# A fused early-fusion block on one core: the first pairs laid out anew, and new hand-written orders for all five engines

## The chip, the cores and the metric

The kernel runs on one core of a Trainium2 chip. Its time is the device time of that core in microseconds (us), taken over several runs; lower is better. TensorE (PE) multiplies and transposes, VectorE (DVE) and ScalarE (ACT) work element by element, GpSimd (POOL) does small tensor work and issues indirect DMAs, SyncE (SP) issues most other DMAs.

## The reference

64 images and 128 text tokens for each become a sequence of 324 tokens of 192 channels, which passes through one mixer with a scan and one feed-forward stage with shared and routed experts. Everything is float32.

```python
pooled = x.reshape(64, 12, 14, 16, 14, 16).sum(axis=(3, 5))          # 16 x 16 patches
h = concatenate([einsum('bcij,ce->bije', pooled, channel_weights).reshape(64, 196, 192), txt], axis=1)
# h = h + attn(layernorm(h))
x_act = silu(causal_conv_4_taps(xn @ W_in + b_in))                   # 384 channels
xs, ds = split(x_act @ W_xp + b_xp, [192])                           # ds: 16 states
dt = softplus(x_act @ W_dt + b_dt)
v  = scan(v_t = exp(-dt_t) * v_{t-1} + ds_t * exp(-dt_t / 2))
us = exp(-k * dt) * v + ds * exp(-dt / 2) * expm1(-k * dt) / expm1(-dt)
y  = concat(xs + us @ W_us + b_us, x_act[..., 192:]) @ W_out + b_out
# h = h + ffn(layernorm(h))
routed = top-2-of-8 experts, each (silu(x @ w_gate[e]) * (x @ w_up[e])) @ w_down[e]
shared = (silu(x @ ws_gate) * (x @ ws_up)) @ ws_down                 # 768 hidden
out = alpha * shared + (1 - alpha) * routed                          # alpha = sigmoid(x @ sg_w + sg_b)
```

## The kernel before

**Tiling.** The 64 images are worked through in 32 pairs, 324 tokens as 3 × 108. The 24 rows (2 images × 12 channels) of a pair come in 21 chunks, each by two DMAs of 112 KB into a ring of seven (`load_chunk`, line 455, SP); `pool_chunk` on DVE (line 1098) sums a chunk and frees its place. PE turns the sums into tokens (`poolp`), and the layer norm follows (`stats` on DVE, `rstd` on POOL at line 722, `norm` on ACT).

**The steps of a pair.** Large products run as float32 in two parts, hi and lo, so ACT writes a hi part and DVE a lo part of most operands (`mixAhi`, `mixAlo`, line 1120). Then come `in`, the convolution (`conv`, DVE, line 1127), `act` on PE, and on POOL `addy` (lines 731 and 732), which adds to `h` and copies the scan's inputs to `zs`, in four steps for a pair. PE transposes `zs` (`dtds`, line 1563), which needs all four; ACT and DVE make dt (`exp1`, `ln`, `exp2`, `sp0`, `sp1`), POOL the scan's factors (`scanin`, line 738), DVE the scan (`scan0` to `scan3`), PE `us`. The second half is normalised again, routed (`route`, `rank`) and runs through twelve units `gate`, `up`, `hid` (DVE, line 1290), `down`; `result` (line 1296) writes `res`, which SP stores.

**Routed experts.** POOL scatters each pair's rows into buckets by expert in DRAM (`scat`, six indirect DMAs an image, line 745) and stores a table of full blocks of 432 rows (`tscat`). Three blocks a pair are worked through three pairs later: SP loads table, rows and expert weights (`tbl`, `rows`, `wts`), PE transposes and multiplies (`bTA`, `bTC`, `bgate`, `bup`, `btail`, `bdown`), ACT scales (`ysc`, line 980), and POOL adds the result into the output by four indirect DMAs (`badd`, line 760). Each `badd` waits until the one before it has completed. After the last pair 15 part blocks follow.

**What sets the order.** Each engine runs one table of steps in a fixed order for every pair: `PE_ORDER`, `DVE_ORDER`, `ACT_ORDER`, `POOL_ORDER` and `SP_ORDER` name a step and the pair it works on relative to the loop's count (`dtds@1`). An engine that waits for one step holds up all that stands behind it.

**The start.** Sixteen weight pieces (two shared gate and up pairs, eight experts, four down pieces) are loaded by SP at set places between image chunks (`PIECE_AT`), split by ACT (at places in `HI_ORDER`) and DVE (lines 1087 and 1090), and twelve of them stored to DRAM for later. Before the loops, `W_xp`, `W_us` and `W_out` are folded into `actw` and `usw`: PE transposes `W_xp`, ACT copies it, PE multiplies, and for `usw` PE multiplies six stacked pieces (`uslT`, kept in `conv`) with `W_out` through two banks of `acc`, DVE adding a bias after each (line 1447). DVE pools 12 chunks first, two more after the fold, then the other seven.

## Time and profile before

| | us |
|---|---|
| runs | 2623.6, 2612.56, 2624.7; median 2623.6 |
| profiled execution | 2611.35 |
| its span | 2609.6 |
| PE busy | 2357.5 (90%) |
| DVE busy | 2193.5 (84%) |
| ACT busy | 1478.3 (57%) |
| POOL busy | 1436.0 (55%) |
| DMA moved | 426.36 MB, mean 163 GB/s |
| TensorE clock, mean granted | 0.962 |

The span runs from the first to the last instruction of the core, and the execution's time lies 1.75 us above it. The shares are means over three stages that differ: a start in which images are awaited, 32 pairs at a steady pace, and a tail of part blocks in which PE is busy little. A page and its views name an instruction by line, engine, operation and `out<-in`; the time in brackets at the end of a timeline row is how long the engine stood idle before it, and what ended that.

### The profile page before, as it was taken

To read this page: it belongs to the slowest core of one execution; us is meant where nothing else is said; L and a number is where in the kernel's file an instruction comes from. 1 tells how busy PE (TensorE), PEld (TensorE's weight loads), DVE (VectorE), ACT (ScalarE), POOL (GpSimd) and SP (SyncE) were. 2 spreads that over 40 slices of the span, in tenths; PEclk is the share of its full clock that TensorE was granted. 3 is DMA by queue.
4 is the path that set the end of the run, shared out by engine and by line. 5 is a ranking of instruction groups with operands and counts; after the bars stand their busy time and mean duration, and the time that the engine had idled before them with its cause. 6 is when DMAs were issued, how large, how long until landed. Compare 5 with 4: busy or idle time off the path is not lost. (4 is left out here: it accounts for less than half of the span.)

```text
span 2609.6 us, 51862 instructions
## 1 busy us (share of the span) xinstructions
PE 2357.5 (90%) x15899; PEld 2233.4 (86%) x15899; DVE 2193.5 (84%) x7359; ACT 1478.3 (57%) x3446; POOL 1436.0 (55%) x1471
## 2 busy tenths in 40 slices
PE   3478999999999999999999999999999999996773
PEld 2368899999999999999999999999999999996662
DVE  3689999999998999999999999899999999863431
ACT  0445566666666665566566666666666656653441
...
GB/s 127 144 176 207 125 174 182 180 178 172 174 175 160 171 156 168 155 182 178 173 174 174 173 177 158 150 174 160 180 183 178 186 170 151 109 113 155 204 173 35
DMA packets 349673, 426.36 MB, mean 163 GB/s; under 512 B 58977, under 2 KB 313522, under 8 KB 335830
## 3 DMA queue, kind: packets, MB, share of 16 engines
...
## 5 line engine op out<-in xcount | busy, mean ns | idle before, releaser
L760 POOL DMA_INDIRECT out_dram<-y,idx x360 | 594.9, 1652 | 473.5 <-ACT y L980 256.7
L745 POOL DMA_INDIRECT expert_rows<-xnf,pos x384 | 390.9, 1018 | 135.8 <-issue 132.6
L1492 PE MATMUL acc<-dnw,hid 128*108 128x192 f32 x2304 | 450.2, 332 | 13.3 <-DVE hid L1290 13.1
L1098 DVE TENSOR_REDUCE pooled<-ring 128x28 f32<-128x448 f32 x672 | 398.0, 612 | 70.3 <-DMA ring<-in_x_dram 66.4
L1492 PEld LDWEIGHTS acc<-dnw,hid 128*108 128x108 f32 x2304 | 374.1, 175 | 28.4 <-DVE hid L1290 24.9
L1127 DVE SCALAR_TENSOR_TENSOR conv<-xin,taps,conv 128x324 f32<-128x324 f32 x576 | 338.5, 588 | 16.5 <-ACT conv L901 1.1
L1492 PE MATMUL gu<-mlpA_hi,upA_hi 128*128 128x324 f32 x768 | 305.4, 398 | 0.0
L980 ACT ACTIVATE y<-acc,gk 108x192 f32<-108x192 f32 x420 | 142.0, 423 | 205.6 <-issue 96.4
L1492 PE MATMUL misc<-actw,conv 128*108 128x224 f32 x1152 | 239.7, 354 | 0.7 <-ACT conv L906 0.7
L1492 PE MATMUL gu<-mlpA_hi,upA_lo 128*128 128x324 f32 x768 | 240.3, 313 | 0.0
L1492 PE MATMUL gu<-mlpC,upC_lo 128*128 128x324 f32 x768 | 239.8, 312 | 0.0
L1492 PE MATMUL gu<-mlpC,upC_hi 128*128 128x324 f32 x768 | 239.7, 312 | 0.0
L1492 PE MATMUL gu<-mlpA_lo,upA_hi 128*128 128x324 f32 x768 | 239.7, 312 | 0.0
L722 POOL TENSOR_TENSOR rstd<-rstd,power 108x3 f32<-108x3 f32 x128 | 148.2, 1158 | 148.1 <-DVE negm L1116 148.1
L731 POOL TENSOR_TENSOR h<-h,yz 108x384 f32<-108x384 f32 (+1 forms) x128 | 128.9, 1088 | 167.6 <-ACT yz L912 162.9
L1492 PE MATMUL gu<-xA_hi,wb 128*128 128x432 f32 x630 | 204.8, 407 | 11.0 <-DMA wb<-expert_weights 8.0
L952 ACT ACTIVATE hid<-gu 128x324 f32<-128x324 f32 x384 | 168.9, 441 | 74.8 <-PE gu L1492 73.5
L1492 PEld LDWEIGHTS misc<-actw,conv 128*108 128x108 f32 x1152 | 196.6, 174 | 16.9 <-issue 1.0
L1290 DVE TENSOR_TENSOR hid<-gu,hid 128x324 f32<-128x324 f32 x384 | 187.3, 488 | 17.1 <-PE gu L1492 14.0
L1492 PE MATMUL acc<-wb,dA_hi 128*108 128x192 f32 x840 | 157.8, 271 | 43.4 <-ACT y L980 39.6
L1492 PE MATMUL gu<-xC,wb 128*128 128x432 f32 x630 | 177.1, 362 | 0.0
L1492 PEld LDWEIGHTS acc<-wb,dA_hi 128*108 128x108 f32 x840 | 126.5, 186 | 50.7 <-issue 48.5
...
## 6 DMA issues: line engine op xcount, KB each, us to landing
...
expert_rows<-xnf,pos POOLq DMA_INDIRECT x384, 2.7
...
```

Source lines behind the costliest of these rows:

```text
L722: pool.tensor_tensor(rstd[0:TM, k, :], rstd[0:TM, k, :], power[0:TM, :], ALU.pow).then_inc(chain_sem, 1)
L731: pool.tensor_tensor(h[0:TM, q.z, b, m, :], h[0:TM, q.z, b, m, :], yz[0:TM, b, m, 0:D], ALU.add)
L745: pool.indirect_dma_start(xs[:, :], bass.IndirectOffsetOnAxis(ap=pos[0:TM, q.z, b, 3 * r + m:3 * r + m + 1], axis=0), xnf[0:TM, q.z, b, m, ...
L760: pool.indirect_dma_start(out_rows, bass.IndirectOffsetOnAxis(ap=idx[0:TM, j.z, n, t:t + 1], axis=0), y[0:TM, p, t, :], None, compute_op=A ...
L952: act.activation(hid[:, u % 3, :], gu[:, 2 * slot_no("gate", u), 0:L], ACT.Silu).then_inc(s_sil, 1)
L980: ins = act.activation(y[0:TM, p, t, :], acc[0:TM, t // 2, D * (t % 2):D * (t % 2 + 1)], ACT.Copy, scale=gk[0:TM, p, 1, t:t + 1])
L1098: dve.tensor_reduce(pooled[:, tile, 2 * G * j:2 * G * (j + 1)], ring[:, c % RING, :].rearrange("p (t k) -> p t k", k=PATCH), AX_X, ALU.add ...
L1127: dve.scalar_tensor_tensor(conv[:, b, e, :], xin[:, e, 2 - j:2 - j + L], taps[:, e, 2 - j:3 - j], conv[:, b, e, :], ALU.mult, ALU.add).the ...
L1290: dve.tensor_tensor(hid[:, u % 3, :], gu[:, 2 * slot_no("gate", u) + 1, 0:L], hid[:, u % 3, :], ALU.mult).then_inc(s_hid, 1)
L1492: return nc.tensor.matmul(dst, w, m, start=start, stop=stop)
```

## The change

Two things are changed together. The work of a pair stays the same.

**The first pairs.** SP goes on with images after the first seven chunks; the texts of the first two pairs are loaded between chunks (`TEXT_AT`), the first three weight pieces after the 20th chunk's turn of pair 0 (`FIRST_PIECES_AT`), the next ones in pair 1 and the other twelve with pairs 3 and 4 instead of 2 and 3 (`PIECE_AT`). Ten of the 21 small loads on ACT's queue are merged into broadcasts. The copy of the transposed `W_xp` goes from ACT to DVE, DVE pools ten chunks before the fold instead of twelve and puts six more between its parts, and the twelve state products go from the prologue to PE's `mixA:0` of pair 0, with one bias addition in two operations before the first `conv`. `load_piece` and `store_expert` are moved in the file and take the engine as an argument, their bodies unchanged.

**The orders.** All six tables are new.

```diff
-POOL_BEFORE = 12
+POOL_BEFORE = 10
...
 POOL_ORDER = (
-    "badd:1@-5 addy:0:0@0 addy:0:1@0 badd:2@-5 addy:1:0@0 addy:1:1@0 rstd:0@1 scat:0@-1 scanin@0 "
-    "rstd:1@1 scat:1@-1 tscat@-1 rstdf:0@0 badd:0@-4 rstdf:1@0 "
+    "addy:1:0@-1 addy:1:1@-1 badd:2@-6 rstd:1@0 scanin@-1 tscat@-2 scat:1@-2 rstdf:0@-1 rstdf:1@-1 "
+    "badd:0@-5 addy:0:0@0 badd:1@-5 addy:0:1@0 rstd:0@1 scat:0@-1 "
 )
...
-        uslT = [conv_flat[:, 2 * E1:2 * E1 + 6 * UC].rearrange("p (c n) -> p c n", c=6),
+        uslT = [yz_flat[:, 0:6 * UC].rearrange("p (c n) -> p c n", c=6), yz_flat[0:R, 6 * UC:12 * UC].rearrange("p (c n) -> p c n", c=6)]
...
-        FOLD_COUNT, SMALL_COUNT = 25, 21
+        FOLD_COUNT, SMALL_COUNT = 25, 11
...
-        PIECE_AT = [(1, 1), (1, 4), (1, 7), (1, 10)] + [(q, c) for q in (2, 3) for c in (1, 4, 7, 11, 14, 18)]
+        PIECE_AT = [(1, 4), (1, 8), (1, 12), (1, 16)] + [(3, c) for c in (1, 4, 8, 11, 15, 18)] + [(4, c) for c in (1, 3, 6, 8, 11, 13)]
...
+            TEXT_AT = {(0, 11): (Index(None, 0), 0), (0, 13): (Index(None, 0), 1), (1, 5): (Index(None, 1), 0), (1, 7): (Index(None, 1), 1)}
+            FIRST_PIECES_AT, LAST_STORE_AT = (0, 19), (4, 15)
...
                         if (q.c, c) in PIECE_AT:
-                            next_weights(PIECE_AT.index((q.c, c)))
+                            n = PIECE_AT.index((q.c, c))
+                            if 3 <= n + 2 < PIECES:
+                                load_piece(sp, n + 2)
+                            if n - 1 >= 4:
+                                store_expert(sp, n - 1)
...
-            for n in range(3):
-                load_piece(n)
-            for q in range(2):
-                for b in range(2):
-                    load_text(Index(None, q), b)
             iterations(SP_STEPS, iteration)
...
-            for f in range(KE):
-                act.wait_ge(s_prep_pe, f + 1)
-                act.activation(wxpT[0][:, P * f:P * (f + 1)], gu[:, f, 0:P], ACT.Copy)
-                act.activation(wxpT[1][:, P * f:P * (f + 1)], gu[0:R, f, P:2 * P], ACT.Copy).then_inc(s_prep_act, 1)
...
+                        if (name, b, k, q.c) == ("conv", 0, 0, 0):
+                            state_weights()
...
+            def state_weights():
+                dve.wait_ge(s_usw, 1)
+                with_bias = bout_st[0:UC, :].unsqueeze(1)
+                dve.tensor_tensor(usw[0:UC, 0:4, :], gu[0:UC, 0:4, 0:D], with_bias.broadcast_to([UC, 4, D]), ALU.add)
+                dve.tensor_tensor(usw[0:UC, 4:6, :], acc[0:UC, 0:2, 0:D], with_bias.broadcast_to([UC, 2, D]), ALU.add)
...
             dve.wait_ge(s_fold, 16 * FOLD_COUNT)
             dve.wait_ge(s_const, 2)
+            for f in range(KE):
+                dve.wait_ge(s_prep_pe, f + 1)
+                dve.tensor_copy(wxpT[0][:, P * f:P * (f + 1)], gu[:, f, 0:P])
+                dve.tensor_copy(wxpT[1][:, P * f:P * (f + 1)], gu[0:R, f, P:2 * P]).then_inc(s_prep_ev, 1)
+            pool_chunk(zero, POOL_BEFORE)
...
-            for c in range(6):
-                dve.wait_ge(s_prep_pe, 9 + c)
-                chain(dve.tensor_tensor(usw[0:UC, c, :], acc[0:UC, c % 2, 0:D], bout_st[0:UC, :], ALU.add))
-            for c in range(POOL_BEFORE, 14):
+            for c in range(POOL_BEFORE + 6, CHUNKS):
                 pool_chunk(zero, c)
...
                 elif name == "mixA":
+                    if (q.c, b) == (0, 0):
+                        state_products()
...
+            def state_products():
+                pe.wait_ge(s_usl, 1)
+                for c in range(6):
+                    dst = gu[0:UC, c, 0:D] if c < 4 else acc[0:UC, c - 4, 0:D]
+                    mm(dst, uslT[0][:, c, :], wout_st[0], True, False)
+                    last = mm(dst, uslT[1][:, c, :], wout_st[1], False, True)
+                last.then_inc(s_usw, 1)
```

POOL in a steady pair, before. `out_dram<-y,idx` is a `badd`, `h<-h,yz` and `zs<-yz` are an `addy`, `expert_rows` is a `scat`, the last row shown is `scanin`.

```order
L760 DMA out_dram<-y,idx 20736x192 x4
L731 TENSOR_TENSOR h<-h,yz 108x384
L732 COPY zs<-yz 108x2x2x16
L731 TENSOR_TENSOR h<-h,yz 108x192
L732 COPY zs<-yz 108x2x16
L760 DMA out_dram<-y,idx 20736x192 x4
L731 TENSOR_TENSOR h<-h,yz 108x384
L732 COPY zs<-yz 108x2x2x16
L731 TENSOR_TENSOR h<-h,yz 108x192
L732 COPY zs<-yz 108x2x16
L722 TENSOR_TENSOR rstd<-rstd,power 108x3
L724 TENSOR_TENSOR shift<-negm,rstd 108x3
```

After `rstd` there follow `scat:0` and `scanin`. The same stretch after the change, from `badd:1` on:

```order
L763 DMA out_dram<-y,idx 20736x192 x4
L734 TENSOR_TENSOR h<-h,yz 108x192
L735 COPY zs<-yz 108x2x16
L725 TENSOR_TENSOR rstd<-rstd,power 108x3
L727 TENSOR_TENSOR shift<-negm,rstd 108x3
L748 DMA expert_rows<-xnf,pos 170208x196 x6
L734 TENSOR_TENSOR h<-h,yz 108x384
L735 COPY zs<-yz 108x2x2x16
L734 TENSOR_TENSOR h<-h,yz 108x192
L735 COPY zs<-yz 108x2x16
L763 DMA out_dram<-y,idx 20736x192 x4
```

`badd:2` has moved from between the images' `addy` steps to behind them, `rstd:0` and `scat:0` stand there now; `rstd:1` and `scanin` follow the last row. On PE the transposes `dtds` move back: before, `gate:4` alone stood between `act:1:1` with `rank:1` and `dtds`; after, these rows end at `dtds` (the row of `zs`), with `bgate:1` (`xA`, `xC`), `down:3` (`acc`) and the end of `up:5` ahead of it, and `poolp:1`, `mixA:0`, `gate:5` and `mixC:0` ahead of those.

```order
L1493 MATMUL gu<-mlpC,upC_hi 128x324
L1493 MATMUL gu<-mlpC,upC_lo 128x324
L1493 MATMUL gu<-xA_hi,wb 128x432 x2
L1493 MATMUL gu<-xA_lo,wb 128x432
L1493 MATMUL gu<-xC,wb 128x432 x2
L1493 MATMUL acc<-dnw,hid 108x192 x3
L1560 MATMUL misc<-ident,zs 96x108 x2
```

and before, from the last product of `act:1:1` with `rank:1` (`hot`) and `gate:4` to `dtds`:

```order
L1492 MATMUL misc<-actw,conv 108x224 x3
L1492 MATMUL misc<-hot,upper 108x24
L1492 MATMUL misc<-hot,ones 108x8 x6
L1492 MATMUL misc<-ones,hot 16x1 x3
L1492 MATMUL gu<-mlpA_hi,upA_hi 128x324
L1492 MATMUL gu<-mlpA_hi,upA_lo 128x324
L1492 MATMUL gu<-mlpA_lo,upA_hi 128x324
L1492 MATMUL gu<-mlpC,upC_hi 128x324
L1492 MATMUL gu<-mlpC,upC_lo 128x324
L1563 MATMUL misc<-ident,zs 96x108 x2
```

So `dtds` now stands behind seven other units where `gate:4` stood before. SP at the start, before: images, pieces (`y`, `bhid`), eight text loads (`h`, the first four shown), then images.

```order
L455 DMA ring<-in_x_dram 128x1x224 x14
L509 DMA y<-in_L_ffn_ws_gate_dram 128x768
L509 DMA y<-in_L_ffn_ws_up_dram 128x768
L511 DMA bhid<-in_L_ffn_ws_gate_dram 128x1x768
L462 DMA h<-in_txt_dram 20x192
```

And after:

```order
L493 DMA ring<-in_x_dram 128x1x224 x38
L500 DMA h<-in_txt_dram 20x192
L501 DMA h<-in_txt_dram 108x192
L493 DMA ring<-in_x_dram 128x1x224 x4
L500 DMA h<-in_txt_dram 20x192
L501 DMA h<-in_txt_dram 108x192
L493 DMA ring<-in_x_dram 128x1x224 x12
L459 DMA y<-in_L_ffn_ws_gate_dram 128x768
```

Here pieces and texts have moved behind 19 and more chunks.

## Rows read from the trace of the kernel before

**Rows 1.** Instructions of line 1296 (`res`) at pairs 3 and 28: durations in ns, first and last start.

```profile
L1296 DVE SCALAR_TENSOR_TENSOR res<-acc,alpha,hf x3: 412/414/414, 406.3 to 407.0; 108x192 f32<-108x192 f32 x3
...
L1296 DVE SCALAR_TENSOR_TENSOR res<-acc,alpha,hf x3: 407/407/408, 2185.0 to 2185.7; 108x192 f32<-108x192 f32 x3
```

**Rows 2.** Busy us by stretch: PE, PEld, DVE, ACT, POOL, PEclk, DMA share, GB/s.

```profile
400.00:450.00 50.00, 49.43 (x358) 47.05 (x357) 47.95 (x165) 31.92 (x75) 28.12 (x30) 1.00 0.74 214
...
407.40:2186.10 1778.70, 1738.80 (x12077) 1664.67 (x12076) 1667.44 (x5626) 1114.01 (x2601) 1070.26 (x1075) 0.99 0.62 171
```

**Rows 3.** Waits from 407.4 to 2186.1 us: total us, times, longest.

```profile
POOL sc L738 <- ACT sc L936: 116.3, 25, 6.9
...
POOL out_dram L760 <- DMA out_dram<-y,idx: 87.1, 25, 5.2
...
PE misc L1563 <- POOL zs L732: 38.5, 22, 3.3
```

**Rows 4.** Timeline of one steady pair (POOL, PE, DVE): start, us, instruction, idle before.

```profile
994.06 1.61 POOL L760 DMA_INDIRECT out_dram<-y,idx  x1 [3.52 <-DMA out_dram<-y,idx]
...
1003.38 0.56 PE L1563 MATMUL misc<-ident,zs 108*96 108x108 f32 x2 [1.58 <-POOL zs L732]
...
1008.05 0.60 DVE L1120 TENSOR_TENSOR xC<-misc,xC 64x432 fp32r<-64x432 f32 x1 [3.14 <-ACT xC L992]
```

**Rows 5.** Timeline of SP's queue at the start.

```profile
0.81 9.64 SPq L455 DMA_DIRECT2D ring<-in_x_dram  x14
...
21.18 21.96 SPq L455 DMA_DIRECT2D ring<-in_x_dram  x24
```

**Rows 6.** Timeline of PE and DVE at the start.

```profile
29.36 0.48 PE L1497 MATMUL gu<-ident,hid 128*128 128x128 f32 x1 [29.36 <-DMA dnw<-in_L_ffn_ws_down_dram]
...
33.55 0.62 DVE L1098 TENSOR_REDUCE pooled<-ring 128x28 f32<-128x448 f32 x1 [15.05 <-DMA ring<-in_x_dram]
...
67.15 0.62 DVE L1098 TENSOR_REDUCE pooled<-ring 128x28 f32<-128x448 f32 x1 [1.54 <-DMA ring<-in_x_dram]
```

**Rows 7.** DVE's waits from 0 to 200, 68 to 130, 160 to 260 us; first `hid`.

```profile
DVE pooled L1098 <- DMA ring<-in_x_dram: 63.7, 29, 15.0
DVE usw L1447 <- PE acc L1492: 9.1, 6, 1.9
...
DVE pooled L1098 <- DMA ring<-in_x_dram: 20.3, 11, 5.7
...
DVE pooled L1098 <- DMA ring<-in_x_dram: 11.2, 9, 6.7
...
L1290 DVE TENSOR_TENSOR hid<-gu,hid x1: 489/489/489, 157.5 to 157.5; 128x324 f32<-128x324 f32 x1
```

**Rows 8.** DVE groups from 0 to 450 us: busy us, mean ns, idle before.

```profile
L1090 DVE TENSOR_TENSOR wb<-y,wb 128x512 fp32r<-128x512 f32 (+1 forms) x10 | 5.9, 630 | 0.0
...
L1087 DVE TENSOR_TENSOR wb<-y,wb 128x768 fp32r<-128x768 f32 x3 | 2.9, 952 | 0.0
```

**Rows 9.** POOL groups from 407.4 to 2186.1 us, columns as in rows 8.

```profile
L760 POOL DMA_INDIRECT out_dram<-y,idx x300 | 497.2, 1657 | 388.6 <-ACT y L980 220.7 <-DMA out_dram<-y,idx 87.1 <-issue 80.8
L745 POOL DMA_INDIRECT expert_rows<-xnf,pos x300 | 305.7, 1019 | 107.1 <-issue 105.2 <-DVE pos L1258 1.9
L722 POOL TENSOR_TENSOR rstd<-rstd,power 108x3 f32<-108x3 f32 x100 | 120.5, 1205 | 34.3 <-DVE negm L1116 34.3
```

**Rows 10.** PE groups by form, same stretch, columns as in rows 8.

```profile
L1492 PE MATMUL acc<-dnw,hid 128*108 128x192 f32 x1800 | 351.5, 332 | 1.1 <-DVE hid L1290 1.1
...
L1492 PE MATMUL misc<-chan,pooled 128*88 128x192 f32 x200 | 40.7, 326 | 0.0
```

**Rows 11.** Timeline of SP's queue and PE in the last pair of blocks.

```profile
2366.63 2.15 SPq L489 DMA_DIRECT2D rows<-expert_rows  x2
...
2387.14 0.36 SPq L489 DMA_DIRECT2D rows<-expert_rows  x1
...
2397.13 0.95 PE L1598 MATMUL misc<-ident,rows 108*128 108x108 f32 x4 [14.50 <-DMA rows<-expert_rows]
```

131 lines of the change are left out of this document (60 added, 71 removed), and 66 rows, old and new, of tables (ACT_ORDER, DVE_ORDER, PE_ORDER, SP_ORDER).

## The prediction

> **What bounds the kernel now.** The views were read in this order: end times of the results (the pace of a pair), busy time by stretch, waits by engine in the steady stretch, the timeline around the largest of those waits, then the same for the first 200 us and for the end.
>
> The last write of `res` of pair 3 ends at 407.4 us and that of pair 28 at 2186.1 us [rows 1]: 25 pairs in 1778.7 us, so 71.15 us for a pair. In the same stretch TensorE is busy for 1738.80 us, 69.55 us a pair, and DVE for 1667.44 us, 66.7 us a pair [rows 2]. TensorE is thus the bound, and of the 39.9 us that it loses there, 38.5 us have one name: the `dtds` transposes (line 1563) wait for POOL's copy of `zs` in 22 of 25 pairs, 3.3 us at most [rows 3]. The timeline of one pair shows the cause [rows 4]. POOL first waits 3.52 us for the completion of the previous block's adds, then issues the four indirect DMAs of `badd:2` from 994.06 us on, and only then turns to the last `zs`; PE starts `dtds` at 1003.38 us after 1.58 us of waiting for it. What stands behind `dtds` in PE's row is late with it: the block transpose `bTC:1` reaches ACT and then DVE late, and DVE stands for 3.14 us in that same pair, until 1008.05 us. So two engines near their limits lose time to one POOL order, which matters because they have 1.6 us (PE) a pair to spare, no more.
>
> The start is bound otherwise: DVE waits for images. The seventh chunk is done by 18.50 us, the eighth follows at 33.55 us after 15.05 us of idle time, since SP, after 14 image DMAs, issues weight pieces and text and returns to images only at 21.18 us [rows 5, 6]. PE's first work starts at 29.36 us, when the last weight to be folded has landed, and DVE waits six times, 9.1 us in all, for the products that become `usw`; the 21st chunk of pair 0 follows at 67.15 us [rows 6, 7]. From 68 to 130 us DVE waits another 20.3 us for chunks, and from 160 to 260 us 11.2 us; the first `hid` comes at 157.5 us [rows 7].
>
> The sum is made against the profiled execution, 2611.35 us; it is the lowest of the four known times, 12.2 us (0.5%) under the median of 2623.6 us.
>
> **Part 1, the start up to the 21st chunk.** SP keeps on with images, at 9.64 us for 14 DMAs [rows 5], so 1.38 us a chunk: chunks 8 to 10 are there some 4 us after the seventh, near 23 us, instead of after 33.55 us. DVE then stops, for a new reason: its next work is the copy of `wxpT`, which it takes over from ACT, and that needs PE's first products, so it begins at 29.4 us plus half a microsecond whatever the images do. The wait of 15.05 us thus shrinks to about 7, not to zero. Behind it the fold runs as before, six chunks lie between its parts and cover PE's product for `actw`, and the six waits of 9.1 us for `usw` are gone, since the twelve products now run after `poolp` and their sums (two DVE operations in place of six) stand much later, before the first `conv`. Together 15 − 7 + 9 = 17 us, so the 21st chunk at about 50 us. Bounds: 10 us if DVE's added copies and PE's products queue badly behind 29.4 us; 20 if the fold waits less. Ten fewer small loads on ACT's queue cost nothing and are counted at nothing: PE's 29.36 us depends on loads that stand ahead of them. PE's twelve state products move behind `poolp:1@0`, where PE otherwise waits for `norm`.
>
> **Part 2, from there to the first `hid`.** Of the 20.3 us of chunk waits from 68 to 130 us, most stand beside pieces 3 to 6, whose loads SP issues between image DMAs. After the change two expert pieces instead of three come before the first `hid`, but texts now stand there as well. I take 13 of the 20.3 us, between 5 and 20. Start in all: 17 + 13 = 30 us, bounds 15 and 40.
>
> **Part 3, the pieces in pairs 3 and 4.** Twelve pieces are now split, loaded and stored while the images of pairs 3 and 4 are loaded, when DVE is nearly full. A piece costs DVE one subtraction of about 0.95 us or two of 0.63 us [rows 8]: 12 × 0.95 to 1.26 is 11 to 15 us of work, of which before about half lay in the waits of 160 to 260 us. I charge 5 us, between 0 and 12. Those waits, 11.2 us, go as SP has nothing but images and texts there: I take 8. DMA could add to it: no window of 50 us moved more than 214 GB/s [rows 2], and two pairs with six pieces each (0.39 MB loaded and 0.77 MB stored for a piece) come near that, which I bound at 0 to 5 us and take as nothing. Net −3 us, between −11 and +12.
> The Trainium skill (DMA: Bandwidth & Descriptors, section Specifications) puts the limit of HBM for one core at about 358 GB/s. By that page the pieces would be free there, and the sum is the one above; by the highest row it could be 5 us longer. No run here moves more than that row, so the trace doesn't settle it.
>
> **Part 4, the steady pairs.** On POOL `badd:2` no longer stands between the two images' `addy`; the row becomes `badd:0`, `addy:0:0`, `badd:1`, `addy:0:1`, `rstd:0`, `scat:0`, `addy:1:0`, `addy:1:1`, `badd:2`. Ahead of the last `zs` there are now `scat:0` and `rstd:0` in place of `badd:2` and its wait. Four issues of a block add are 4 × (1.66 + 0.32) = 7.9 us, six of a scatter 6 × (1.02 + 0.35) = 8.2 us, `rstd` 1.2 us [rows 9]. Measured from the end of `badd:1`, the last `zs` comes 9.4 us plus the four `addy` steps after the change; before, it was 7.9 us plus the same steps plus the wait for completed adds, 87.1 us over 25 pairs [rows 3], so 3.5 us: 11.4 us. That alone is 2 us. The larger part is on PE: `dtds` moves back behind `poolp:1`, `mixA:0`, `gate:5`, `mixC:0`, `up:5`, `bgate:1` and `down:3`, where before only `gate:4` stood between it and `act:1:1`; `poolp:1` is 2 × 40.7 us over 50, 1.6 us, and `down:3` 351.5 us over 300, 1.2 us [rows 10]; the five others, none of them as long as `down:3`, I put at 3 us together, less `gate:4` and `rank:1` at 1: some 5 us as an estimate. So 7 us are gained against a wait of 1.54 us on average and 3.3 us at most: the wait goes. `bTC:1`, which DVE waited for, now stands well before `dtds`.
> PE's floor is then 69.55 us a pair, a gain of at most 1.6 us; DVE's 66.7 us, plus the short gaps between its instructions, is the next limit. I take two thirds of the 1.54 us, 1.0 us a pair; the pair before and after the 25 share it in halves, so 26 pairs: −26 us, bounds −15 and −40. ACT loses two table loads a pair (`exp1`, `ln`, `exp2` stand together), which I count at nothing since ACT is busy 63% of the stretch [rows 2]; if it were late somewhere, this would help. The wait for the block adds moves off the path: `badd:2` now follows `badd:1` by more than 14 us.
> What is added there: `scanin` stands behind `badd:2` and `rstd:1` instead of behind `rstd:0` and `scat:0`, 9.1 us after the last `addy` against 9.4 before. POOL waited for its input in every pair, 116.3 us in 25 [rows 3], so that place is not late by itself.
>
> **Part 5, the end.** In the last pair of blocks SP now issues `wts:0`, and with it the first loads of the tail, ahead of `rows:0` and `rows:1`, and `rows:2` right behind. Before, `rows:0` and `rows:1` went out at 2366.63 us and `rows:2` at 2387.14 us, and PE stood 14.5 us, until 2397.13 us, for it [rows 11]. One of the three comes earlier by some 5 us, the other two up to 15 us later; the adds on POOL, spaced by DMA completion, pass both on only in part. I take 0, between −8 and +8.
>
> **Sum.** 2611.35 − 30 − 3 − 26 + 0 = 2552 us for an execution like the profiled one; if the runs lie between that and their median as before, 2555 us. Adding half the spread of each part, the forecast's own range is 2520 to 2585 us.
>
> **Rivals.** (a) The start gains, the steady pairs don't: another wait takes the place of `dtds`, most likely `scat:0` standing for positions from DVE ahead of `addy:1:0`, or `scan0` standing for `scanin`. For it: DVE's order is new in every place, and DVE has 4 us a pair beyond its work. Against: POOL waited for positions 1.9 us in 25 pairs before [rows 9]. 2611 − 33 = 2578 us. (b) The steady pairs gain, the start doesn't: DVE stands for the fold weights at 29.4 us with ten chunks pooled, seven in the ring, and what it could not pool there it must pool later; SP's 1.38 us a chunk, with texts and pieces, then sets the first `hid` again. The start gives 8 instead of 33: 2611 − 8 − 26 = 2577 us. (c) Both at once: about 2600 to 2611, within the band of no change. (d) Slower: POOL becomes the chain. If `badd:1`, which waits for ACT's `y` (220.7 us in 25 pairs [rows 9]), is not ready sooner than now, then `addy:0:1`, `rstd:0`, `scat:0` and `addy:1` all queue behind it, and any stop of `scat:0` adds to `dtds` in full. The start's 33 us are used up when each of 26 pairs takes 1.3 us longer than now, 72.4 us, and 13 us of loss come at 72.9; a stop as long as the one of `badd:2` was, 3.5 us, less the 1.0 us gained, makes a pair 2.5 us longer and gives 2611 − 33 + 65 = 2643 us. Against it: the 7 us of part 4.
>
> **How the numbers follow.** Forecast 0.52, (a) 0.16, (b) 0.14, (c) 0.09, (d) 0.09, of which 0.06 slower and 0.03 in the band. The prediction is 2555 us, its own range 2520 to 2585 us. For 8 in 10 the range takes (a) and (b) with their spread and leaves out (c), (d) and the forecast's far end: 2515 to 2602 us. About 0.5%, 13 us, is what a measurement here tells from no change. Faster by more: 0.82 (forecast, (a), (b)); within: 0.12; slower: 0.06.
>
> **What would show it.** Right: the 21st chunk of pair 0 pooled near 50 us and a first `hid` near 128 us; DVE's chunk waits before 200 us falling from 63.7 to under 35 us; no DVE wait for `usw`; `dtds` waiting for `zs` under 0.3 us a pair; PE busy over 69 of 70.2 us a pair. Wrong: `dtds` still waiting on `zs`; POOL's `scat:0` or DVE's `scan0` with a wait of more than 1 us a pair; DVE idle until 33 us; pairs 1 to 4 slower than before by more than 10 us together; or the stretch from the last pair's result to the end longer than now by more than 8 us.

## The result and the profile after

The changed kernel takes 2582.68 us (median; 2581.74 to 2586.9) against 2618.08 us for the kernel before in its four known runs: 0.9881 of the time, 95% interval 0.9842 to 0.9919, so 1.2% faster. The forecast was 2555 us. The profiled execution takes 2586.9 us with a span of 2585.2 us; before it was 2611.35 and 2609.6 us.

The first table cuts both spans at the ends of results, as [rows 1] did (res *n* is the last write of `res` of pair *n*, the tail runs from res 31 to the end).

| us | before | after | difference | forecast |
|---|---|---|---|---|
| chunk 21 of pair 0 pooled | 67.8 | 42.0 | −25.8 | about 50 |
| first `hid` | 157.5 | 145.4 | −12.1 | about 128 |
| res 0 | 225.1 | 211.8 | −13.3 | |
| pair 1 | 60.0 | 81.3 | +21.3 | |
| pairs 2 and 3 | 122.3 | 129.2 | +6.9 | |
| **start, to res 3** | 407.4 | 422.3 | **+14.9** | −33 |
| **25 pairs, res 3 to res 28** | 1778.7 | 1746.2 | **−32.5** | −26 for 26 |
| **pairs 29 to 31** | 182.5 | 175.6 | **−6.9** | none |
| **tail** | 241.1 | 241.0 | **−0.1** | 0 |

The steady gain is larger than forecast, the gain of the start not only failed to come but turned into a loss. A part of that loss is only a shift, as the same two stretches of before and after show (columns as in [rows 2]; first to res 3, then pairs 29 to 31):

```profile
0.00:407.40 407.40, 299.89 (x1746) 267.26 (x1746) 314.47 (x1060) 185.10 (x427) 122.61 (x208) 0.93 0.51 160
0.00:422.30 422.30, 309.99 (x1774) 276.74 (x1774) 326.19 (x1084) 178.62 (x421) 118.71 (x207) 0.87 0.51 159
...
2186.10:2368.60 182.50, 179.92 (x1267) 173.10 (x1265) 136.65 (x506) 97.99 (x230) 114.29 (x107) 0.99 0.45 115
2168.50:2344.10 175.60, 173.55 (x1236) 167.36 (x1236) 131.07 (x488) 91.03 (x221) 116.71 (x109) 1.00 0.48 117
```

The new orders put 28 matmuls more ahead of res 3, and about as many fewer are left for the last three pairs, which are 6.9 us shorter. Start and last pairs belong together: their net loss is 8.0 us.

The steady stretch of after, as [rows 2] (us, busy time of each engine and its instructions, granted clock, DMA share, GB/s):

```profile
core 0: us, PE busy (x) PEld busy (x) DVE busy (x) ACT busy (x) POOL busy (x), PEclk, DMA share, GB/s
422.30:2168.50 1746.20, 1726.25 (x12076) 1644.87 (x12075) 1648.61 (x5627) 1043.57 (x2551) 1050.46 (x1076) 1.00 0.64 174
```

PE is now busy 69.05 of 69.85 us a pair. All its named waits in that stretch, and DVE's and POOL's largest (us in total, times, longest), which answer to [rows 3]:

```profile
PE misc L1493 <- DVE us L1179: 7.8, 25, 0.3
PE misc L1493 <- DVE xC L1111: 7.1, 25, 0.3
PE acc L1493 <- DVE res L1287: 3.4, 19, 0.3
PE misc L1560 <- DVE mixA_lo L1111: 0.6, 2, 0.3
...
DVE xC L1111 <- ACT xC L983: 15.5, 25, 0.6
...
POOL rstd L725 <- DVE negm L1107: 360.8, 50, 7.8
```

The wait for `zs` is gone, and nothing longer than 0.6 us has taken its place on PE or DVE. POOL's timeline shows why, beside [rows 4]: the last copy of `zs` comes ahead of `badd:2`,

```profile
1007.20 1.01 POOL L734 TENSOR_TENSOR h<-h,yz 108x384 f32<-108x384 f32 x1
1008.14 0.25 POOL L735 COPY zs<-yz 108x64 f32<-108x64 f32 x1
1008.35 0.61 POOL L734 TENSOR_TENSOR h<-h,yz 108x192 f32<-108x192 f32 x1
1008.91 0.20 POOL L735 COPY zs<-yz 108x32 f32<-108x32 f32 x1
1009.30 1.63 POOL L763 DMA_INDIRECT out_dram<-y,idx  x1 [0.18 <-issue]
...
1018.41 0.36 POOL L741 TENSOR_TENSOR sc<-sc 96x108 f32<-96x108 f32 x1 [0.35 <-ACT sc L927]
```

and `dtds` on PE, which reads it, starts at 1012.18 us, 3.07 us after its end.

The start answers to [rows 6] and [rows 7]. PE's first work, and DVE's stops beside it (in brackets: idle time before and what ended it):

```profile
23.70 0.48 PE L1498 MATMUL gu<-ident,hid 128*128 128x128 f32 x1 [23.70 <-DMA dnw<-in_L_ffn_ws_down_dram]
...
24.53 0.29 DVE L1422 COPY conv<-gu 128x128 f32<-128x128 f32 x1 [2.76 <-PE gu L1499]
...
145.41 0.50 DVE L1281 TENSOR_TENSOR hid<-gu,hid 128x324 f32<-128x324 f32 x1 [4.22 <-ACT hid L943]
```

DVE's waits for images before 200 us fell from the 63.7 us of [rows 7] to 36.5. What ate the gain is in ACT's row, around the end of pair 0: the splits of two late pieces.

```profile
243.91 0.84 ACT L863 ACTIVATE wb<-y 128x768 fp32r<-128x768 f32 x1 [12.51 <-DMA expert_weights<-wb]
...
253.31 0.84 ACT L863 ACTIVATE wb<-y 128x768 fp32r<-128x768 f32 x1 [8.31 <-DMA expert_weights<-wb]
```

ACT stands 20.8 us for two pieces, and the pair stands with it: in the ten-microsecond windows of that place PE runs 24, 8 and 23 matmuls.

```profile
230.00:240.00 10.00, 4.11 (x24) 3.03 (x22) 6.20 (x22) 1.40 (x5) 4.56 (x6) 0.98 0.61 206
240.00:250.00 10.00, 2.18 (x8) 1.78 (x8) 2.02 (x3) 1.09 (x2) 1.27 (x2) 0.50 0.51 171
250.00:260.00 10.00, 5.36 (x23) 4.83 (x24) 4.92 (x18) 3.25 (x10) 0.10 (x1) 0.50 0.52 178
```

### The profile page after: what moved, and what is told of

It reads as the page before. It is cut to its first block, busy times and chain, and to the rows that moved or that the text cites. A ratio compares the mean times of both kernels' runs of the same rounds, so it can differ in the third digit from the quotient of the medians.

```text
span 2585.2 us, 51781 instructions
## 1 busy us (share of the span) xinstructions
PE 2349.5 (91%) x15899; PEld 2217.1 (86%) x15899; DVE 2179.8 (84%) x7361; ACT 1393.5 (54%) x3381; POOL 1414.6 (55%) x1471
## 4 chain that ended last, share of the span: by engine, by line
PE 45%; DVE 30%; issue 10%; DMA 6%; POOL 4%; ACT 2%; SPq 1%; ACTq 1%; DVEq 0%; POOLq 0%
PE gu L1493 16%; PE misc L1493 13%; PE acc L1493 12%; DVE pooled L1089 4%; DMA out_dram<-y,idx 4%; DVE conv L1118 3%; DVE hid L1281 3%; POOL out_dram L800 2%; DVE res L1287 2%; PE misc L1515 2%; POOL out_dram L763 2%; PE misc L1595 2%; DVE stats L1099 2%; DVE gsc L1223 1%; DMA ring<-in_x_dram 1%
## 5 line engine op out<-in xcount | busy, mean ns | idle before, releaser
L763 POOL DMA_INDIRECT out_dram<-y,idx x360 | 587.5, 1632 | 174.8 <-issue 107.2
L1493 PE MATMUL acc<-dnw,hid 128*108 128x192 f32 x2304 | 442.2, 330 | 0.0
L725 POOL TENSOR_TENSOR rstd<-rstd,power 108x3 f32<-108x3 f32 x128 | 142.8, 1116 | 536.0 <-DVE negm L1107 536.0
L1089 DVE TENSOR_REDUCE pooled<-ring 128x28 f32<-128x448 f32 x672 | 396.1, 610 | 37.9 <-DMA ring<-in_x_dram 36.5
L1493 PEld LDWEIGHTS acc<-dnw,hid 128*108 128x108 f32 x2304 | 368.0, 174 | 6.4
L1118 DVE SCALAR_TENSOR_TENSOR conv<-xin,taps,conv 128x324 f32<-128x324 f32 x576 | 323.7, 562 | 15.6
L1493 PE MATMUL gu<-mlpA_hi,upA_hi 128*128 128x324 f32 x768 | 285.2, 371 | 0.1
L1493 PE MATMUL gu<-xA_hi,wb 128*128 128x432 f32 x630 | 212.1, 419 | 21.8 <-DMA wb<-expert_weights 14.4
L734 POOL TENSOR_TENSOR h<-h,yz 108x384 f32<-108x384 f32 (+1 forms) x128 | 120.0, 938 | 170.2 <-ACT yz L903 152.9
L1493 PEld LDWEIGHTS acc<-wb,dA_hi 128*108 128x108 f32 x840 | 119.2, 180 | 49.7 <-issue 49.4
```

Source lines behind the costliest of these rows:

```text
L725: pool.tensor_tensor(rstd[0:TM, k, :], rstd[0:TM, k, :], power[0:TM, :], ALU.pow).then_inc(chain_sem, 1)
L734: pool.tensor_tensor(h[0:TM, q.z, b, m, :], h[0:TM, q.z, b, m, :], yz[0:TM, b, m, 0:D], ALU.add)
L763: pool.indirect_dma_start(out_rows, bass.IndirectOffsetOnAxis(ap=idx[0:TM, j.z, n, t:t + 1], axis=0), y[0:TM, p, t, :], None, compute_op=A ...
L1089: dve.tensor_reduce(pooled[:, tile, 2 * G * j:2 * G * (j + 1)], ring[:, c % RING, :].rearrange("p (t k) -> p t k", k=PATCH), AX_X, ALU.add ...
L1118: dve.scalar_tensor_tensor(conv[:, b, e, :], xin[:, e, 2 - j:2 - j + L], taps[:, e, 2 - j:3 - j], conv[:, b, e, :], ALU.mult, ALU.add).the ...
L1493: return nc.tensor.matmul(dst, w, m, start=start, stop=stop)
```

## Experiments on the steady pairs

**The start alone.** The changed kernel with all six tables of before put back, and with the old places and load lead of the pieces.

```diff
-        PIECE_AT = [(1, 4), (1, 8), (1, 12), (1, 16)] + [(3, c) for c in (1, 4, 8, 11, 15, 18)] + [(4, c) for c in (1, 3, 6, 8, 11, 13)]
+        PIECE_AT = [(1, 1), (1, 4), (1, 7), (1, 10)] + [(q, c) for q in (2, 3) for c in (1, 4, 7, 11, 14, 18)]
```

> The changed kernel's prologue (images first, fold on DVE, state products in PE's mixA:0) with the five orders, the split places and the piece places of the kernel before; only the first three pieces stay after the 20th chunk. Theory A (the 15 us lost by pair 3's result come from the piece places in pairs 3 and 4 and ACT's standing there): the first hid comes at 140 us or sooner, pair 3's result at 395 us or sooner, steady pairs at 71.2 us, the whole 10 to 17 us below the kernel before. Theory B (the new prologue itself gives nothing, since pieces that come later take the place of the images): first hid near 155 us, pair 3's result at 405 to 410 us, the whole within 5 us of the kernel before.

2595.95 us, 0.9927 (0.9892 to 0.9962). Res 3 comes at 390.1 us, 17.3 earlier than before, and the pace is 71.01 us, near the 71.15 of before. So the prologue has a gain of its own, and the steady gain is the orders'. (The profiled execution is the fastest of ten, 7.5 us under their median.)

**POOL's order alone**: the kernel before with the two new lines of `POOL_ORDER`, as in the diff above, and nothing else.

> The kernel before with one edit: POOL's new order. By the sum of the prediction POOL's row alone is worth 2 us of the 7: the wait of dtds falls from 1.54 us a pair to between 0.2 and 0.8 us, and a steady pair takes 70.2 to 70.7 us in place of 71.15. If the row on POOL is the whole cause, a pair takes 69.9 us; if the place of dtds on PE is, it stays at 71.0 or more.

2936.23 us, 1.1224 (1.1181 to 1.1266): 81.98 us a pair. The waits between 500 and 2400 us, and POOL's row in one pair:

```profile
PE misc L1563 <- POOL zs L732: 239.3, 23, 10.5
...
POOL rstd L722 <- DVE negm L1116: 451.8, 93, 9.2
POOL h L731 <- ACT yz L912: 285.2, 23, 12.7
...
1036.71 1.25 POOL L731 TENSOR_TENSOR h<-h,yz 108x384 f32<-108x384 f32 x1 [12.41 <-ACT yz L912]
...
1049.37 0.89 POOL L722 TENSOR_TENSOR rstd<-rstd,power 108x3 f32<-108x3 f32 x1 [2.71 <-DVE negm L1116]
...
1060.44 0.20 POOL L732 COPY zs<-yz 108x32 f32<-108x32 f32 x1
```

In the new POOL row `badd:1`, `rstd:0` and `scat:0` stand between the first `addy` and the last two. With the old orders of the other engines the first `addy` waits 12.4 us for ACT's `yz` in every pair, and all three come behind it. From the first `addy` to the last `zs` POOL takes 23.9 us here, and 15.1 us before (from 988.13 us in the pair of [rows 4]). The stand of `rstd:0` for DVE's statistics is 2.7 us of it, the six issues of `scat:0` are 7.6 us, and `zs` is 10.4 us late for PE in every pair. The row that was to be worth 2 us costs 11 without its partners.

**`badd:2` back between the `addy`**, the rest as changed.

```diff
-    "addy:1:0@-1 addy:1:1@-1 badd:2@-6 rstd:1@0 scanin@-1 tscat@-2 scat:1@-2 rstdf:0@-1 rstdf:1@-1 "
-    "badd:0@-5 addy:0:0@0 badd:1@-5 addy:0:1@0 rstd:0@1 scat:0@-1 "
+    "addy:1:0@-1 addy:1:1@-1 rstd:1@0 scanin@-1 tscat@-2 scat:1@-2 rstdf:0@-1 rstdf:1@-1 "
+    "badd:0@-5 addy:0:0@0 badd:1@-5 addy:0:1@0 badd:2@-5 rstd:0@1 scat:0@-1 "
```

> The changed kernel with badd:2 moved back on POOL to where it stood before, behind addy:0:1 and ahead of rstd:0, scat:0 and addy:1:0. dtds starts 2.9 us after the last zs in the changed kernel; badd:2 adds 7.9 us and a wait for the adds of badd:1 ahead of it. Expected: dtds waits 5 us or more in every pair, a steady pair takes 73 to 76 us, the whole 90 to 160 us longer. If scat:0 rather than badd:2 sets the last zs, a pair stays under 71 us.

2785.0 us in two runs, 1.0661 (1.0579 to 1.0742), 77.09 us a pair. Waits between 430 and 2160 us:

```profile
PE misc L1493 <- ACT yz L903: 134.5, 23, 6.9
...
ACT xn L882 <- POOL shift L727: 203.6, 23, 9.9
...
DVE hid L1281 <- ACT hid L943: 115.5, 23, 6.1
```

Not one of PE's waits is for `zs`, which the expectation had named. The late step is `rstd:0` behind `badd:2`: ACT stands 8.9 us a pair for the shift of the norm, the copy of `yz` stands close behind it in ACT's row, and PE waits 5.8 us a pair for that `yz`.

**`dtds` earlier** by `up:5`, `bgate:1` and `down:3` in PE's row, the rest as changed.

```diff
-gate:5@0 mixC:0@2 up:5@0 bgate:1@-3 down:3@0 dtds@1 bup:1@-3
+gate:5@0 mixC:0@2 dtds@1 up:5@0 bgate:1@-3 down:3@0 bup:1@-3
```

> The changed kernel with dtds moved ahead on PE by three units (up:5, bgate:1, down:3), some 3.2 us. With 2.9 us between the last zs and dtds the wait should come back, at 0.2 to 0.6 us a pair, and a pair should take 69.9 to 70.3 us. If the 7 us of the prediction were right, 5.5 us would be spare, no wait comes and the pair stays at 69.85 us.

2651.87 us in two runs, 1.0151 (1.0074 to 1.0228), 72.34 us a pair, and one wait on PE (430 to 2200 us):

```profile
PE misc L1560 <- DVE mixA_lo L1111: 68.9, 25, 3.1
```

2.76 us a pair, as much as the pair grows (2.49). `zs` would have been there: what `dtds` needs at its earlier place is the bank of `misc` that `mixA:0` filled and DVE empties with `mixA_lo`. The place of `dtds` is worth 2.5 us, but for another reason than the one forecast.

## Experiments on the start

All have the new prologue. Times are read as in the first table, each from one profiled execution. The changed kernel and the one with old orders and late pieces load a piece two places ahead and store it one place later; the others load three ahead and store at once, as before. Where pieces stand elsewhere than in the changed kernel, the places of ACT's splits (`HI_ORDER`) were moved with them, and the old orders have splits of their own. So these runs compare whole layouts of the pieces, not SP's places alone. Up to res 0 a kernel with new orders also does some 21 matmuls more than one with old orders (624 and 603 in the first and third row).

| kernel | orders | expert pieces | first `hid` | res 0 | pair 1 | res 3 |
|---|---|---|---|---|---|---|
| changed | new | pairs 3, 4 | 145.4 | 211.8 | 81.3 | 422.3 |
| start alone | old | pairs 2, 3 | 142.2 | 207.8 | 60.0 | 390.1 |
| old orders, late pieces | old | pairs 3, 4 | 136.1 | 192.7 | 100.8 | 420.6 |
| lead of three | new | pairs 3, 4 | 149.7 | 217.5 | 72.0 | 417.7 |
| pieces in pairs 2, 3 | new | pairs 2, 3 | 160.3 | 230.6 | 58.7 | 415.7 |
| pieces in pairs 2 to 4 | new | every 5 chunks | 157.0 | 219.7 | 62.6 | 412.0 |
| late and spread | new | every 4.5, pairs 2 to 5 | 150.4 | 213.0 | 63.2 | 407.6 |
| the same, chunks moved | new | the same | 150.3 | 212.9 | 62.2 | 401.6 |
| moved in two passes | new | the same | 148.8 | 211.2 | 62.1 | 399.3 |

**Load lead of three places** instead of two.

```diff
-if 3 <= n + 2 < PIECES: load_piece(sp, n + 2)
-if n - 1 >= 4: store_expert(sp, n - 1)
+if n + 3 < PIECES: load_piece(sp, n + 3)
+if n >= 4: store_expert(sp, n)
```

> The changed kernel with one edit: at each piece place SP loads the piece three places ahead and stores the piece split there, as the kernel before does, where the change loads two ahead and stores the one before. Theory A (ACT stands in its row for a piece's load and for the store of the piece whose place it takes, 26 us from 160 to 260 us): these waits fall under 8 us, pair 1 takes 65 us or less in place of 81.3, pair 3's result comes at 407 us or sooner, the whole is 13 to 20 us below the changed kernel. Theory C (six pieces a pair are too much work or transfer for pairs 3 and 4, whatever their lead): the waits only move, pair 3's result stays within 4 us of 422 us.

2581.7 us, 0.9869 (0.9831 to 0.9906). ACT's stands for pieces fall to one of 10.7 us, and pair 1 to 72.0 us, but the first `hid` is 4.3 us later. Res 3, at 417.7 us, meets neither theory.

**First pieces after the ninth chunk's turn** of pair 0 instead of the 20th (`FIRST_PIECES_AT` (0, 8)).

> The changed kernel with one edit: the first three weight pieces are loaded after the ninth chunk's turn of pair 0 instead of after the 20th. If DVE's wait for ACT's first split (4.4 us) and the 7.2 us wait for a chunk behind it are what holds PE for the lo part of mixC (12.7 us), PE starts the in products of pair 0 some 8 to 10 us sooner, the first hid comes near 137 us in place of 145.4, and pair 0's result 5 to 8 us sooner; the later stand of ACT for pieces is unchanged, so that pair 3's result gains 0 to 6 us. If the pieces only push images back, the first hid stays within 3 us.

2585.58 us, 0.9883 (0.9843 to 0.9923). Chunk 21 comes at 51.2 us, 9 later, since the loads stand ahead of images; the first `hid` stays at 145.0. So what chunk 21 gains or loses does not reach the first `hid`.

**Pieces in pairs 2 and 3, and every five chunks from pair 2 to 4**, both with the lead of three; the first four stay.

```diff
+[(q, c) for q in (2, 3) for c in (1, 4, 7, 11, 14, 18)]
+[(q, c) for q in (2, 3, 4) for c in (2, 7, 12, 17)]
```

> The changed kernel with the twelve later pieces back in pairs 2 and 3 (places 1, 4, 7, 11, 14, 18), loaded three places ahead, and split by ACT at steps that fit the new order. Theory A (the loss up to pair 3's result is that of the piece places, with ACT's standing for them, and not of the new orders): pair 1 takes 60 to 66 us, pair 3's result comes at 392 to 404 us (390 as with the old orders, plus about 7 us that the new orders shift from the end to the start), steady pairs 69.85 us, the whole 18 to 28 us below the changed kernel. Theory D (the new orders themselves are slow in the first pairs): pair 3's result stays above 412 us.

> As the run with the pieces in pairs 2 and 3, but four pieces each with pairs 2, 3 and 4 (places 2, 7, 12, 17). If the count of pieces a pair is what costs (SP's issue of 5 to 7 us a piece, one store behind the other), this is the best of the three: pair 3's result 4 to 10 us before that of the changed kernel with two pairs of six, in either place. If it is the stand of ACT in pair 3 and 4 by itself, the third group of four costs again and the result lies between the changed kernel and the run with pairs 2 and 3.

2579.77 us (0.9876, 0.9819 to 0.9934) and 2575.37 us (0.9859, 0.9800 to 0.9918). Pair 1 is normal again; the first `hid` and res 0 pay instead. The pieces are not hidden in either place, and res 3, at 415.7 us in the first kernel, is what theory D wanted: something in the new orders themselves makes the first pairs long.

**Seven chunks of pair 2 (14 to 20) moved behind `hid:0` and the six steps after it, one behind each, in DVE's pass for pair 0**: in the changed kernel, and in the one with pieces every five chunks.

> The changed kernel with one edit, for the first pair alone: DVE pools the last seven chunks of pair 2 behind hid:0 of pair 0 instead of ahead of it (54 + 9 chunks stand ahead of the first hid in the new order, 54 in the old; the first hid came within 5 us of the 63rd chunk in every run with the new order, of the 54th with the old). Theory E (those chunks, at the pace at which images come, are what the start lost): the first hid comes with the 56th chunk, at 130 to 136 us in place of 145.4, pair 0's result 8 to 14 us sooner; pair 1 still stands for pieces, so that pair 3's result gains 0 to 12 us. Theory D' (the first hid comes late for another reason, the weights or the scan): it stays within 3 us of 145 us.

> Both edits: the seven chunks behind the first hid, and the twelve later pieces with pairs 2, 3 and 4, loaded three places ahead. By theory A and E together the first hid comes at 143 to 148 us in place of 157.0 (the same pieces without the deferral), pair 3's result at 398 to 406 us in place of 412.0 and 422.3, steady pairs 69.85 us, and the whole is 16 to 24 us below the changed kernel, near 2562 us. If the pairs behind it wait for those chunks in turn, pair 3's result stays at 408 to 414 us.

2586.78 us (0.9888, 0.9866 to 0.9911) and 2580.7 us (0.9870, 0.9853 to 0.9888). The first `hid` moves by 1.6 and 2.0 us only (143.8, 155.0). That the new orders put more chunks ahead of it (63 against 54) is not what delays it. Neither kernel is faster for it: res 3 comes at 421.2 and 415.1 us, where 398 to 406 was expected of the second. With the same move in pair 1's pass as well the second kernel takes 2583.77 us (0.9883, 0.9861 to 0.9904), with res 3 at 416.7 us: a miss too.

**Old orders, late pieces**: the fourth place of the table of orders and places.

> The five orders of before with the prologue of the changed kernel, as in the run of the prologue alone, but with the expert pieces in pairs 3 and 4 and the load lead of the changed kernel. It fills the fourth place of a table of two: orders old or new, pieces early or late. If the orders make the pieces dear (any place costs about the same in the new ones), the result of pair 3 stays near the 390.1 us of the prologue alone, at most 396, and the span near 2587 to 2593. If the late places and the short lead do it (splits that stand for the store of the piece before), the same stop appears here: pair 1 or 2 longer than 60 us by 10 or more, the result of pair 3 at 405 or later, and the span at 2600 or more. The steady pace stays at 71.0 either way.

2635.25 us, 1.0076 (1.0047 to 1.0105). The first `hid` comes 21.4 us earlier than before and res 0, at 192.7 us, 32.4 earlier; then pair 1 takes 100.8 us. The pace, expected at 71.0 us, is 71.50, for a reason that no run shows. ACT's stands for pieces are there too, longer:

```profile
226.08 0.94 ACT L865 ACTIVATE wb<-y 128x512 fp32r<-128x512 f32 x2 [11.42 <-DMA expert_weights<-wb]
237.41 0.94 ACT L865 ACTIVATE wb<-bhid 128x512 fp32r<-128x512 f32 x2 [9.03 <-DMA expert_weights<-wb]
249.32 0.84 ACT L862 ACTIVATE wb<-y 128x768 fp32r<-128x768 f32 x1 [9.37 <-DMA expert_weights<-wb]
```

So the late pieces, with their short lead, cost with either set of orders, and the early ones were not free either: 15.1 us at res 0 (207.8 against 192.7).

**Stores taken from SP's row.** Each row above names the store of an earlier piece, whose place `wb` the split needs. Here ACT issues it itself, right ahead of its next split; in the changed kernel, in the one with old orders and late pieces, and with the lead of three.

```diff
+                        if pieces[0] - 1 >= 4:
+                            store_expert(act, pieces[0] - 1)
                         weights_hi(pieces[0])
```

> The changed kernel with the twelve stores of split expert pieces taken from SP's queue: ACT issues the store of a piece right ahead of its split of the next one. If SP's row is the cause of pair 1's 81.3 us (a store goes out some 10 us after its split, behind image chunks and loads, and ACT then stands for its completion), ACT's two long stands for a store (12.5 and 8.3 us) fall under 3 us together, pair 1 takes 60 to 68 us, the result of pair 3 comes at 402 to 410 and the span is 2565 to 2574. If the DMA queues as a whole are what is late (the stores land late whoever issues them), the stands stay, pair 1 stays over 75 and the span within 5 us of 2585.

> The orders of before with the late pieces (pair 1 at 100.8 us, span 2633.5), and the stores of the pieces issued by ACT instead of SP. By the theory of SP's row: pair 1 falls to 60 to 70 us, the result of pair 3 to 380 to 390, the span to 2593 to 2603, with the first hid still near 136. By the theory of late DMA: pair 1 stays over 90.

> The changed kernel with the load lead of three places and the stores issued by ACT. The lead alone gave a pair 1 of 72.0 and a span of 2576.8. If the lead and the store's issuer act on the same stop, this gives about what the moved stores give alone, span 2563 to 2574, pair 1 at 60 to 66. If SP's load of a piece is what stands in the way (it waits for the subtraction of the third piece before), pair 1 stays at 70 or more.

2585.88 us (0.9906, 0.9871 to 0.9940), 2625.44 us (1.0053, 1.0017 to 1.0089) and 2584.74 us (0.9894, 0.9846 to 0.9941): pair 1 takes 82.0, 102.2 and 74.3 us, as before the move. The theory that the stores' place in SP's row makes the stop falls; what was expected of late DMA came (stands that stay, pair 1 over 75 us, the span within 5 us of 2585). ACT's row in the first of them, and SP's row ahead of it (`y<-in_L_ffn_w_down_dram` is the load of the piece):

```profile
246.59 0.84 ACT L859 ACTIVATE wb<-y 128x768 fp32r<-128x768 f32 x1 [14.40 <-DMA y<-in_L_ffn_w_down_dram]
...
227.31 5.39 SPq L493 DMA_DIRECT2D ring<-in_x_dram  x4
232.75 1.28 SPq L467 DMA_DIRECT2D y<-in_L_ffn_w_down_dram  x1
234.07 1.51 SPq L468 DMA_DIRECT2D y<-in_L_ffn_w_down_dram  x1
235.62 3.50 SPq L467 DMA_DIRECT2D y<-in_L_ffn_w_down_dram  x1
239.16 0.54 SPq L468 DMA_DIRECT2D y<-in_L_ffn_w_down_dram  x1
239.74 4.18 SPq L493 DMA_DIRECT2D ring<-in_x_dram  x4
```

The same split now stands 14.4 us for its load: of the two things it needs, load and store, the profile names the one that came last, and with the store out of the way the load is as late. SP turns to this load at 232.75 us, when ACT is already waiting for it (since 232.2), and has no gap in its row. The four image DMAs ahead of it take 5.39 us, of which 0.9 is waiting for a place in the ring; the first fourteen took 0.69 each [rows 5], and in the changed kernel four among the pieces take 3.06 us (at 237.25 us), 0.77 each.

**Late and spread.** With the lead of three, the twelve pieces on 51 chunk places instead of 34 (the expectation counts 54), and ACT's splits moved to fit.

```diff
-PIECE_AT = ... [(3, c) for c in (1, 4, 8, 11, 15, 18)] + [(4, c) for c in (1, 3, 6, 8, 11, 13)]
+PIECE_AT = ... [(2, 18), (3, 2), (3, 7), (3, 12), (3, 16), (3, 20), (4, 4), (4, 8), (4, 13), (4, 17), (5, 1), (5, 5)]
```

> The changed kernel with the load lead of three places and the twelve expert pieces spread over 54 places, from chunk 18 of pair 2 to chunk 5 of pair 5, one about every 4.4 chunks instead of every 3.3. If SP is behind its row because the pieces come too densely for it (its lead over the pooling fell from seven chunks to 3 or less in pair 1), ACT's stands for pieces fall to under 8 us in all, pair 1 takes 60 to 66 us and pair 2 about 60, the result of pair 3 comes at 402 to 409 and the span is 2560 to 2569. If each piece costs its own 1.5 to 2 us wherever it stands, the result of pair 3 stays at 412 to 418 and the span at 2573 to 2579.

2570.38 us (2568.25 to 2572.66), 0.9829 (0.9789 to 0.9869); every run is below the lowest of the changed kernel's, though taken in another batch. Pair 1 takes 63.2 us and res 3 comes at 407.6, both as the theory of density wants, though the moved splits may share in it; pair 2 takes 62.4 us, and the span, 2570.9, is 2 us above its range. ACT stands for no piece any more:

```profile
258.86 0.84 ACT L860 ACTIVATE wb<-y 128x768 fp32r<-128x768 f32 x1
268.08 0.83 ACT L860 ACTIVATE wb<-y 128x768 fp32r<-128x768 f32 x1
284.78 0.83 ACT L860 ACTIVATE wb<-bhid 128x768 fp32r<-128x768 f32 x1
```

**First chunks moved.** The traces of old and new orders part at 51 us. In the new DVE row chunks of pair 1 stand ahead of `mixAlo:0` of pair 0, and one is missing (changed kernel):

```profile
60.05 0.62 DVE L1089 TENSOR_REDUCE pooled<-ring 128x28 f32<-128x448 f32 x1 [7.18 <-DMA ring<-in_x_dram]
...
63.80 0.49 DVE L1111 TENSOR_TENSOR mixC<-misc,mixC 64x324 fp32r<-64x324 f32 x1
...
64.44 0.61 PE L1493 MATMUL misc<-mixA_hi,inA_hi 128*128 128x324 f32 x1 [12.66 <-DVE mixC L1111]
```

With the old orders and late pieces `mixC` is written at 53.86 us. Chunks 5 to 9 of pair 1 were moved behind it in DVE's first pass, then those of pair 2 in the second pass as well, on top of the spread pieces; DVE's row in that pass:

```diff
-pool:5@3 weigh:1@0 bgk:1@-3 pool:6@3 pool:7@3 dClo:0@-3 mixAlo:0@2 pool:8@3 mixClo:0@2 hid:5@0 pool:9@3 stats:1@2
+weigh:1@0 bgk:1@-3 dClo:0@-3 mixAlo:0@2 mixClo:0@2 hid:5@0 stats:1@2 pool:5@3 pool:6@3 pool:7@3 pool:8@3 pool:9@3
```

> The kernel with the pieces spread over 54 places, and in the first pass of DVE's row alone chunks 5 to 9 of pair 1 moved behind mixAlo:0, mixClo:0 and stats:1 of pair 0. In the changed kernel DVE stood 7.2 us for such a chunk with mixAlo:0 behind it, and wrote mixC of pair 0 at 63.8 us, against 53.9 us in the kernel with the old orders and the same prologue. If this is what delays the first hid in the new orders, mixC comes near 54 to 56 us, the first hid at 139 to 144 instead of 150.4, the result of pair 0 at 202 to 207 instead of 213.0, the result of pair 3 at 397 to 402 and the span at 2560 to 2565. If the wait is only passed on (the chunks are missed a little later), mixC comes early and the first hid stays at 148 or later and the span within 3 us of 2570.9.

> As the kernel with the first chunks moved, and the same move in the second pass too (chunks 5 to 9 of pair 2 behind mixAlo:0 and mixClo:0 of pair 1). If images are what the first pairs wait for, the second move gives a further 2 to 6 us at the first hid or at pair 1; if the chunks of pair 2 are there in time, it gives nothing and may cost up to 3 us, since DVE must pool them later among denser work.

2565.99 us (0.9821, 0.9785 to 0.9856) and 2564.35 us (2561.99 to 2569.44; 0.9816, 0.9780 to 0.9852). `mixC` comes at 52.98 us in the first, 10.9 earlier than in the kernel with the spread pieces, yet the first `hid` stays at 150.3: the theory falls, the wait is passed on. The gain is in pair 2 instead (62.4 to 57.6 us), so that res 3 comes 6 us earlier; why there, these runs don't show. The last two kernels differ by less than their runs scatter; both are the fastest measured, faster than the kernel before by 1.8%. Their res 3, at 401.6 and 399.3 us, has the 28 matmuls more ahead of it, which the last three pairs give back (175.7 us in both), so that it is not far behind the 390.1 us of the old orders.

## Why the prediction was right and wrong, step by step

The measured time lies just inside the range of 2520 to 2585 us, but that is no support for the sum: between the profiled executions 24.5 us were gained where the sum has 59, and +14.9, −32.5 and −6.9 us stand where it has −33, −26 and nothing. (Half the spread of each part adds up to 44.5 us, so by its own rule the range would have been about 2508 to 2597 us.)

**Part 1** was right in kind, too small in size. DVE stopped for PE's first products as it said, but at 24.5 us, not 29.9: PE's first work came at 23.70 instead of the 29.36 us of [rows 6], and DVE's stops for them are 2.76 and 1.7 us, not 7. The term left PE's start where it was. Two edits may have moved it, the merged small loads, counted at nothing, and the first pieces, which no longer load beside the weights; no run took them apart. Chunk 21 came at 42.0 us, 8 earlier than said and beyond the part's own bound.

**Part 2 failed first.** It took chunk 21 and DVE's image waits as what sets the first `hid`. Chunk 21 moved by −25.8 us and the image waits before 200 us by −27.2 (from 20.3 to 12.9 us between 68 and 130 us), the first `hid` by −12.1. Moving chunk 21 back by 9 us left the first `hid` alone, moving seven chunks behind it gave 2 us, and writing `mixC` 10.9 us earlier gave nothing. With the old orders the term comes nearer (first `hid` at 136.1 us, 21 earlier than before; res 0 32 earlier). With the new ones pair 0 takes 9 us more up to the first `hid` and 19 more up to res 0, which the text had no term for, since it read the new orders at the steady pairs alone. A part of the 19 is work done sooner: from the first `hid` to res 0 PE runs 374 matmuls, busy for 57.3 of 66.4 us, and with the old orders 356, busy for 53.5 of 56.6 us.

**Part 3 failed most.** It charged 0 to 12 us for the pieces, by DVE's subtractions and by bytes, and had no term for the later places, the shorter lead and the later stores. Measured in pair 1: 21 us with the new orders, 41 with the old. (The 11.2 us of image waits from 160 to 260 us did go, all of them.) A split needs its load landed and an older store completed; both go out from SP's row in order, behind image DMAs, and ACT stands in its own row meanwhile, with DVE's split and the next pair behind it. The sum had priced work and rate, not the time from a place in SP's row to the landing. The landings had not grown: a store of 768 KB took 8.4 us from issue to landing (median, 150 to 420 us), and 8.3 before (60 to 420 us). How the time divides between SP's row and the landing is not shown; in the kernel with ACT's stores the four loads of a piece went out from 232.75 to 239.70 us, and the split began at 246.59. A longer lead took a part of the cost back and wider places with other splits the rest (81.3, 72.0 and 63.2 us in pair 1). The part's doubt on bandwidth was no issue: while ACT stands, the core moves 171 GB/s, and 260 in another window of one of these kernels,

```profile
160.00:170.00 10.00, 7.81 (x52) 6.62 (x50) 8.24 (x42) 1.36 (x5) 7.71 (x7) 1.00 0.77 260
240.00:250.00 10.00, 2.19 (x8) 1.78 (x8) 2.01 (x3) 1.09 (x2) 1.27 (x2) 0.50 0.38 120
```

(the kernel with ACT's stores; the second is its stop). The Trainium skill's figure for HBM (DMA: Bandwidth & Descriptors, section Specifications, about 358 GB/s), by which the pieces would be free, is not contradicted by these windows, but it did not decide: the stop comes with the DMA engines 38% busy. The text's own sign against itself was met: pairs 1 to 4 took 280.3 us against 251.9, 28 more, where it had set 10.

**Part 4** held in its result and not in its parts. The `zs` wait went to nothing, PE's floor was 69.05 instead of 69.55 us, and the pair came to 69.85 (forecast 70.15). The 1.30 us are 0.8 of waits and 0.5 of PE's own time, at the same number of matmuls (12077 and 12076); the second goes with the granted clock of the stretch, 0.99 before and 1.00 after, for which the text had no term. But "that alone is 2 us" for POOL's row was false: that row alone is a loss of 11 us a pair. The text measured from the end of `badd:1` and did not see that `badd:1` now comes behind the first `addy` and its wait for ACT; what follows is near rival (d), stops ahead of the last `addy`. The text's 7 us would have left 5.5 us between the last `zs` and `dtds`, where 3.07 were found. And `dtds` could not have stood three units earlier for a reason the text did not see, the bank of `misc`. The steps were priced one by one, where each holds only with the others.

**Part 5** was right: 241.1 and 241.0 us. PE stood 10.4 us for `rows` in place of 14.5, and in the tail 14.4 us for weights in place of 8.0. The last three pairs gained 6.9 us for which no term stood; every kernel that has the new orders whole has it (175.6 to 175.9 us), none with the old ones (182.3 to 182.7), and it is the other side of the matmuls done ahead of res 3.

**Rivals.** Nearest is (b), steady gain without the start: 2577 us, measured 2587 in the profiled execution. Its mechanism, DVE standing at the fold weights, was not the one found; the start was not merely kept but lost 14.9 us, 8.0 of them net of the last pairs.

**Open** is why the first `hid` comes later with the new orders; three theories for it fell (chunk 21, the number of chunks ahead, `mixC` behind a missing chunk). Nor was it tried what brought PE's start forward.
